# Two rearranged projection schedules, a bias addition and a scaling at other places, and two output projections ahead of the gate

## The edit

The two schedules get another order, and in five steps (one of the first group, four of the last) a projection is made in two halves: chunks 0 and 1 of its four in the step before, chunks 2 and 3 in its own step. GpSimd's four additions of the feed-forward's bias come behind its last split of attention outputs, its preparation of the gate's weights one step earlier. VectorE's four scalings of the second norm's first sequence go from group 14 to group 15, the last. Of the four output projections in the epilogue the first two are made ahead of the gate, each without its last chunk.

```diff
--- before.py
+++ after.py
@@ -765,8 +765,11 @@
     PROLOGUE = [("V", 0, 0), ("K", 0, 0), ("Q", 0, 0), ("V", 0, 1), ("K", 0, 1), ("Q", 0, 1)]
     NEXT = ["V0+", "K0+", "Q0+", "V1+", "K1+", "V2+"]
     MIDDLE = ["Q1", "K2", "Q2", "V3", "O0", "O1", "K3", "Q3", "O2", "O3"] + NEXT
-    FIRST = ["V2", "K2", "Q2", "V3", "", "", "K3", "", "Q3", ""] + NEXT
-    LAST = ["Q1", "K2", "Q2", "V3", "", "O0", "K3", "Q3", "", "O1", "", "O2", "", "O3", "", ""]
+    FIRST = ["V2", "K2", "", "V3", "", "Q2", "K3", "Q3", "", ""] + NEXT
+    LAST = ["Q1", "", "V3", "K2", "Q2", "O0", "K3", "Q3", "", "O1", "", "O2", "", "O3", "", ""]
+
+
+    HALVED = {0: (5,), GROUPS - 1: (2, 9, 11, 13)}
 
     def item_of(g, name):
         if not name:
@@ -776,6 +779,11 @@
 
     SCHEDULE = [[item_of(g, name) for name in
                  (FIRST if g == 0 else LAST if g == GROUPS - 1 else MIDDLE)] for g in range(GROUPS)]
+
+    def begun(g, step):
+
+        return SCHEDULE[g][step + 1] if step + 1 in HALVED.get(g, ()) else None
+
     EPILOGUE = [("O", GROUPS - 1, j) for j in range(T)]
     ORDER = PROLOGUE + [item for steps in SCHEDULE for item in steps if item] + EPILOGUE
     NUMBER = {item: n for n, item in enumerate(ORDER)}
@@ -823,7 +831,9 @@
     users = list(PROLOGUE)
     for g, steps in enumerate(SCHEDULE):
         for step, item in enumerate(steps):
-            users += ([item] if item else []) + [("T", *tile) for tile in turned_in(g, step)]
+            half = begun(g, step)
+            users += [half] if half else [item] if item and step not in HALVED.get(g, ()) else []
+            users += [("T", *tile) for tile in turned_in(g, step)]
             if g == GROUPS - 1 and step >= STEPS - 2:
                 users += [("X", 2 * (step - STEPS + 2) + e) for e in range(2)]
     users += EPILOGUE
@@ -1054,17 +1064,13 @@
                 me.after.pool_split(WEIGHT_GROUPS.index(g), step - 7)
             if g == WEIGHT_GROUPS[0] and step == 6:
                 me.after.pool_clear()
-            if g == GROUPS - 1 and step == 10:
+            if g == GROUPS - 1 and step == 9:
                 pool.wait_ge(proj_mm, made("K", g, 3))
                 me.after.pool_gate()
             if g >= GROUPS - 2 and step < T:
                 if step == 0:
                     pool.wait_ge(held.bo_loaded, 16)
                 add_bo(nc, held, g - GROUPS + 2, 0, [step])
-            if g == GROUPS - 1 and step in (9, 11, 13, 14):
-                if step == 9:
-                    pool.wait_ge(av_mm, TILES * g)
-                me.after.pool_first_bias((9, 11, 13, 14).index(step))
 
     def gpsimd_all():
         for t in range(LEAD):
@@ -1073,6 +1079,8 @@
             pool_group(g)
         for j in (PAIRS - 2, PAIRS - 1):
             split_out(GROUPS - 1, j)
+        for i in range(T):
+            me.after.pool_first_bias(i)
 
     me.gpsimd_all = gpsimd_all
 
@@ -1295,7 +1303,9 @@
             norm2.variance(nc, 0)
         if step == 12:
             norm2.inverse(nc, 0)
-        norm2.scale(nc, x2, x2, {12: [0], 13: [1, 2], 15: [3]}.get(step, []))
+
+    def norm_last(step):
+        held.norm2.scale(nc, held.x2[:, 0, :, :], held.x2[:, 0, :, :], {5: [0], 9: [1], 11: [2], 13: [3]}.get(step, []))
 
     def vector_group(g):
         last = g == GROUPS - 1
@@ -1322,6 +1332,8 @@
                 pt_lo_tile(*tile)
             if g == GROUPS - 2:
                 norm_first(step)
+            if last:
+                norm_last(step)
             if last and step == STEPS - 2:
                 me.after.turn_lo(0, 0, (0, 1), first_bank)
 
@@ -1450,13 +1462,12 @@
     def tensor_group(g):
         for step in range(STEPS):
             item, tiles = SCHEDULE[g][step], ahead(g, step)
-            if item:
-                project(item)
-                for tile in tiles:
-                    scores(*tile)
-            elif tiles:
-                scores(*tiles[0])
-                scores(*tiles[1])
+            if begun(g, step):
+                project(begun(g, step), range(K // 2))
+            elif item:
+                project(item, range(K // 2, K) if step in HALVED.get(g, ()) else range(K))
+            for tile in tiles:
+                scores(*tile)
             for tile in valued_in(g, step):
                 values(*tile)
             for tile in turned_in(g, step):
@@ -1488,12 +1499,11 @@
             tensor_group(g)
         for t in range(TILES - T - FLIPPED, TILES - FLIPPED):
             values(GROUPS - 1, t)
+        for item, t in zip(EPILOGUE[:2], range(TILES - FLIPPED, TILES)):
+            values(GROUPS - 1, t)
+            project(item, range(K - 1))
         pe.wait_ge(p_exp, TILES * GROUPS)
         me.after.gate(0, 0)
-        for t in range(TILES - FLIPPED, TILES):
-            values(GROUPS - 1, t)
-        for item in EPILOGUE[:2]:
-            project(item, range(K - 1))
         for item in EPILOGUE[:2]:
             project(item, [K - 1])
         me.after.turn_logits(0)
```

## The program it belongs to

```python
x = layernorm(x + attn(x, W))                       # one head, width 512, upper triangle
q, k, v = x @ Wq + bq, ctx @ Wk + bk, ctx @ Wv + bv # 16 heads of 64
att = softmax((q * scale) @ k.T)                    # scale = 1 / sqrt(8)
x = layernorm(x + (att @ v) @ Wo + bo)
scores = softmax(x @ W_gate)                        # 7 logits; w = top two, normalised, then summed
x = layernorm(x + x @ W_shared.T + w * (x @ W_expert.T) + bias)
```

## The kernel as it stood

| what | before |
|---|---|
| median of three runs | 1884.81 us |
| lowest, highest | 1884.73, 1887.82 us |
| the profiled execution's own time | 1884.64 us |
| its span | 1882.7 us |
| TensorE (PE) busy | 1851.0 us, 98% |
| VectorE (DVE) busy | 1573.8 us, 84% |
| ScalarE (ACT) busy | 1160.6 us, 62% |
| GpSimd (POOL) busy | 1041.9 us, 55% |
| PE in the chain that ended last | 89% |

### Profiler output for the unedited kernel

The page is one execution under the profiler, slowest core; times in us unless marked ns, Lnnn a source line. Parts: engine busy times, 40 slices in busy tenths (PEclk is TensorE's granted clock), DMA queues, the critical chain, the costliest instruction groups (busy, mean ns, idle before and its releaser), DMA issues.

```text
span 1882.7 us, 28845 instructions
## 1 busy us (share of the span) xinstructions
PE 1851.0 (98%) x8863; PEld 1528.0 (81%) x8863; DVE 1573.8 (84%) x3386; ACT 1160.6 (62%) x2461; POOL 1041.9 (55%) x1108
## 2 busy tenths in 40 slices
PE   9999999989999999999999999999999999999998
PEld 8888888768888888888888888888888877678887
DVE  6676666789898998999889898998989999858887
ACT  5444555567777676777767777777777766622221
POOL 2322234146567775665666565565666666736773
PEclk9999999999999999999999999999999999999999
DMA  5777787875858777585785957667486776412121
GB/s 224 274 290 278 282 305 277 319 251 184 262 167 299 227 248 231 150 268 168 236 268 165 303 151 254 209 194 238 147 267 208 229 235 197 142 67 86 59 81 67
DMA packets 200920, 400.39 MB, mean 213 GB/s; under 512 B 18112, under 2 KB 82112, under 8 KB 198592
## 3 DMA queue, kind: packets, MB, share of 16 engines
q1 hardware_dynamic: 164720, 329.08, 53.2%
q10 hardware_dynamic: 36048, 69.48, 11.2%
HBM read 211.31 MB, written 88.08 MB: 159 GB/s over the span
## 4 chain that ended last, share of the span: by engine, by line
PE 89%; DVE 6%; POOL 2%; DMA 2%; ACT 1%; issue 1%; ACTq 0%; POOLq 0%; DVEq 0%
PE a_proj L1407 17%; PE a_turned L1407 16%; PE a_av L1446 11%; PE a_score L1420 11%; PE a_proj L48 9%; PE a_proj L1832 5%; PE a_av L1832 5%; PE a_score L48 3%; PE a_av L48 3%; PE a_turned L1430 3%; PE a_proj L1430 2%; DVE all_negmax L1224 1%; DVE c_squares L1280 1%; DMA all_second_buffer<-x1T_scratch 1%; PE a_score L1807 1%
## 5 line engine op out<-in xcount | busy, mean ns | idle before, releaser
L1010 POOL TENSOR_SCALAR c_prob<-c_prob,all_rden 128x512 f32<-128x512 f32 x512 | 351.9, 695 | 498.4 <-DVE all_rden L1230 498.3
L1090 ACT ACTIVATE c_prob<-a_score,all_negmax 128x512 f32<-128x512 f32 x512 | 347.7, 684 | 196.6 <-DVE all_negmax L1224 193.5
L1224 DVE TENSOR_REDUCE all_negmax<-a_score 128x1 f32<-128x512 f32 x512 | 328.9, 684 | 97.4 <-PE a_score L1420 97.3
L1017 POOL TENSOR_TENSOR c_landing<-c_landing,c_flip_hi 128x512 fp32r<-128x512 f32 x250 | 317.8, 1292 | 4.0 <-ACT c_flip_hi L1140 4.0
L1280 DVE STREAM_TRANSPOSE c_squares<-c_prob 128x256 f32<-128x256 f32 x500 | 291.8, 622 | 3.3 <-POOL c_prob L1010 3.1
L1420 PE MATMUL a_score<-c_ks,c_qs 128*128 128x512 f32 x1024 | 278.2, 393 | 9.5 <-ACT c_prob L1090 9.4
L1420 PEld LDWEIGHTS a_score<-c_ks,c_qs 128*128 128x128 f32 x1024 | 190.6, 188 | 55.1 <-issue 9.4
L1446 PE MATMUL a_av<-c_pt,c_vs 128*128 128x512 f32 x512 | 159.4, 393 | 0.0
L343 POOL TENSOR_SCALAR s_prob<-s_prob,s_rden 128x512 f32<-128x512 f32 x32 | 22.2, 693 | 228.3 <-DVE s_rden L515 228.3
L1140 ACT CAST c_flip_hi<-c_landing 128x512 fp32r<-128x512 f32 x250 | 143.3, 625 | 1.7 <-issue 1.6
L1407 PE MATMUL a_proj<-all_third_buffer,all_first_buffer 128*128 128x512 f32 x564 | 141.8, 400 | 0.6 <-DVE c_ks L1249 0.6
(11 more groups left out here) (230 smaller groups left out, 4023.3 us busy)
## 6 DMA issues: line engine op xcount, KB each, us to landing
c_landing<-c_squares SPq DMA_DIRECT2D x500, 128.0 KB, 2.7
c_wk<-wk_scratch SPq DMA_DIRECT2D x64, 512.0 KB, 3.7
c_wq<-wq_scratch SPq DMA_DIRECT2D x64, 512.0 KB, 4.6
c_ks<-c_ks SPq DMA_DIRECT2D x128, 256.0 KB, 3.6
all_first_buffer<-ctxT_scratch ACTq DMA_DIRECT2D x60, 512.0 KB, 8.1
all_second_buffer<-x1T_scratch ACTq DMA_DIRECT2D x60, 512.0 KB, 6.9
ctxT_scratch<-s_csp SPq DMA_DIRECT2D x8, 2048.0 KB, 7.4
c_y<-y_steps_scratch SPq DMA_DIRECT2D x16, 1024.0 KB, 5.6
```

Source lines behind the costliest of these rows:

```text
L1010: nc.gpsimd.tensor_scalar(prob[:, n % 2, i, :], prob[:, n % 2, i, :], rden[:, n % 2, i:i + 1], 1.0, ALU.mult, ALU.mult).then_inc(p_ready, 1)
L1017: nc.gpsimd.tensor_tensor(whole, as_f32(whole), by_square(as_f32(flip_hi_part[:, k, :])), ALU.subtract).then_inc(flip_lo, 1)
L1090: nc.scalar.activation(prob[:, n % 2, i, :], spsum[:, i % 2, :], ACT.Exp, bias=negmax[:, n % 2, i:i + 1], scale=1.0, accum_out=den[:, n % ...
L1224: nc.vector.tensor_reduce(negmax[:, n % 2, i:i + 1], spsum[:, i % 2, :], AX.X, ALU.max, negate=True).then_inc(smax, 1)
```

## A guess before measuring

TensorE bounds the body of cross attention, but at both ends it waits, and the change was to shorten those waits. Terms 2.5 + 3.5 + 3.5 = 9.5 us gave 1875.3 us, range 1870 to 1881.

## Measured

New time over old: 0.9963, so close to no change.

| | before | after |
|---|---|---|
| median of seven runs | 1884.73 us | 1877.74 us |
| lowest, highest | 1882.55, 1887.82 us | 1877.02, 1880.21 us |
| ratio, with its 95% interval | | 0.9963 [0.9951, 0.9975] |
| the profiled execution's own time, its span | 1884.64, 1882.7 us | 1877.74, 1875.7 us |

A forecast was written before the change was run, and what follows sets the result against it.

The forecast's parts named there:

- the first group's schedule: First group of cross attention: reordered projections fill steps where TensorE waits for exponentials, 2.5 us saved net.
- the last group: Last group of cross attention: bias additions behind GpSimd's last split and halved projections cut TensorE's waits, 3.5 us saved.
- the order in the epilogue: End of the last group: two output projections ahead of the gate remove its 2.66 us wait and some slow pace, 3.5 us.
- 3.85 us behind the last values: Epilogue: GpSimd's final pair ends 3.85 us after the last values, so the gate just covers the output projections' last chunk.
- Net: 2.5 us: First group: about 3 us back before K3; the 1.35 us context wait moves earlier, hidden by steps 8 and 9's waits.
- Of 7.6 us I expect 3.5 back: Last group: of TensorE's waits, 5.5 us for GpSimd's subtraction and 2.1 us for exponentials, 3.5 us come back.
- the 2 MB expert load ahead of the squares: Slower case, SyncE's queue: each head after head 1 waits for this load, 12 us lost, 1887 us; chance of slower 0.04.
- take a little: Last group: the four scalings VectorE now does there take a little of the 3.5 us gain; no size given.

## Looking back

### Why the prediction was right on the time and wrong in two of its three terms

I forecast 9.5 us less (1875.3 us, range 1870 to 1881): 2.5 us from the first group's schedule, 3.5 us from the last group, 3.5 us from the order in the epilogue. Measured were 7.0 us less, 1877.74 us. The direction and the range were right, but by luck in part: one term was right, two failed, and a gain in group 14 that I had not seen made up for some of what they lacked.

**The main cause of the gain is the order in the epilogue.** Before, the feed-forward's gate stood directly behind the values and waited 2.66 us for VectorE's low parts; two output projections without their last chunk now fill that time. Alone on the kernel before, this part gave 1880.7 us against 1884.8 us, 4.1 us of the 7.0. I said 3.5 us. The mechanism was as forecast; I undersized the pace. Behind the wait the gate ran 2.73 us and now runs 1.98 us, and four value matmuls that started every 0.43 us now start every 0.23 us: 0.75 + 0.8 + 2.66 is 4.2 us of the 4.4 us by which the stretch is shorter in the trace. The granted clock over 1654 to 1660 us before was 0.90, in the changed kernel 1.00:

```profile
1654.00:1660.00 6.00, 3.34 (x12) 2.43 (x12) 2.82 (x5) 2.11 (x4) 1.16 (x1) 0.90 0.00 0
```

```profile
1654.00:1660.00 6.00, 6.00 (x27) 4.79 (x26) 1.59 (x3) 1.27 (x2) 2.94 (x3) 1.00 0.00 0
```

The last chunk needs GpSimd's last split of attention outputs. I placed it 3.85 us behind the last values; it ended at 1658.96 us (1657.67 + 1.29), and the chunk's first matmul stands at 1659.02 us with no wait. That step held by a hair.

**First group: 2.5 us forecast, nothing measured.** With the old first schedule put back alone the kernel took 1878.0 us, the same as with the new (1877.7 us). I expected 3 us back before the third K projection, and the empty steps 8 and 9 to hide the wait for context by waits of their own. Both came in part: the K projection started at 388.63 us instead of 390.90 us (1.7 us earlier, counted from each kernel's first scores), and the 2.1 us of waits for context went. The failed step is "Net: 2.5 us", in two ways. First, it took the waits of steps 8 and 9 for a cover and not for a loss: they are 1.24 and 0.91 us where 0.20 and 0.18 us stood, and TensorE starts the first V projection of the next group at 407.99 us, before at 407.52 us. Its waits for exponentials in this stretch are 5.2 us, as before (5.3 us). What was left of the gain was the context wait alone: the scores behind that V projection came at 410.84 us instead of 413.10 us.

Second, I followed this gain to the next wait and not to the one behind it. Two steps later the next group's first Q projection needs x, whose pieces come over DMA engines that are full, and in five of the six profiles with the load of y in its place it starts between 421.4 and 421.8 us, whichever the schedule (423.2 us in the sixth). With SyncE's load of y, the 1 MB to which the output projections are added, and of the output bias four steps later and all else as changed, it starts at 418.9 us and the kernel takes 1874.8 us; with the old first schedule as well it starts at 419.1 us and the kernel takes 1875.8 us. The Trainium skill says, on the page DMA: Bandwidth & Descriptors, section Issuing engines are not separate DMA queues, that transfers run on the same 16 DMA engines and interleave whichever engine issued them. The trace agrees: beside SyncE's y load of 1 MB the slowest of ScalarE's x pieces flies 11.0 us, without it 6.9 us (median 7.1 and 5.8 us).

**Last group: 3.5 us forecast, 0.1 us measured.** I said that TensorE waits 7.6 us there, mostly for a GpSimd that is nearly full and has bias additions between its tiles, and that 3.5 us would come back once they left and the halved projections spread TensorE's work. From the scores of step 15 of group 14 to the last row of values TensorE took 81.33 us before and 81.28 us after. The failed step is "Of 7.6 us I expect 3.5 back": it priced GpSimd by its busy share and not by what the chain of waits holds of the moved work. In the kernel before that chain does run through GpSimd from 1630.26 to 1645.00 us, but only 0.95 us of the gate's preparation and 0.77 us of a bias addition stand in it (start us, us, what):

```profile
1632.91 0.47 POOL f_G L1623
...
1637.91 0.77 POOL f_z L1637
...
1643.66 1.29 POOL c_landing L1017
```

In the changed kernel it runs through VectorE until 1639 us, in step after step, with ScalarE's exponential between, and reaches GpSimd only for the last subtraction. Two of the scalings that were moved into this group stand in it, 0.53 and 0.83 us:

```profile
1623.88 0.53 DVE all_x L120
...
1632.19 0.83 DVE all_x L120
...
1633.66 0.62 ACT c_prob L1098
...
1637.12 0.61 DVE all_negmax L1232
...
1640.00 1.28 POOL c_landing L1027
```

So the tiles of step 14 were ready 1.2 us earlier (70.10 us after those scores, before 71.28 us), and not 3.5. And the 1.2 us were lost behind the wait: TensorE, which came to step 14 early, waited 2.27 us in one piece instead of 0.91 us, the granted clock over the next 6 us was 0.72 instead of 1.00, and the way to its next matmul on such tiles took 9.38 us instead of 8.25 us. With both old schedules put back and no projection in halves the kernel took 1878.1 us, the same again; there the tiles were ready after 70.65 us, TensorE waited 0.93 us for them, and the clock stayed at 1.00.

That the chain through VectorE is the limit is read from the trace and not shown by a run. The one run that took work from VectorE in this group, with the scalings put back in group 14, does not settle it: it fell 2.4 us behind the changed kernel early in the stretch, by a wait of 1.53 us and slow pace behind it, and made up 2.2 us later, 1.1 us of them by full pace behind step 14. The bias additions at their old places with the scalings in the last group were not tried, so how much of the 1.2 us is due to each part of the change stays open. What I named as the way to a slower kernel, the 2 MB expert load ahead of the squares, did not come: their median flight in this stretch is 2.6 us before and after.

**Group 14: nothing forecast, 1.5 to 2.8 us measured.** Three steps of it took 2.76 us less than before, and 1.54 us less than with the scalings put back. I wrote only that the scalings would "take a little" of the last group's gain, and never priced what they free where they left. VectorE's timeline of the kernel before has it (GpSimd's next to it):

```profile
1559.64 1.24 DVE L104 TENSOR_TENSOR all_norm_t<-all_norm_t,all_norm_variance 128x4 f32<-128x4 f32 x1
...
1562.17 1.47 DVE L120 TENSOR_SCALAR all_x<-all_x,all_norm_mean,all_norm_r 128x512 f32<-128x512 f32 x1
1563.56 1.27 DVE L1224 TENSOR_REDUCE all_negmax<-a_score 128x1 f32<-128x512 f32 x2
```

```profile
1559.58 1.28 POOL L1033 TENSOR_TENSOR c_op<-c_osum,c_op 128x512 fp32r<-128x512 f32 x1
1560.82 2.54 POOL L1017 TENSOR_TENSOR c_landing<-c_landing,c_flip_hi 128x512 fp32r<-128x512 f32 x2
```

The first scaling, 1.47 us, stands right ahead of the maxima at 1563.56 us for which ScalarE's exponentials and TensorE's next scores wait: 1.98 us there, 0.62 us in the changed kernel, and in the profile before also slow pace behind it. With the scalings put back alone the wait of 1.98 us came back and the kernel took 1879.3 us instead of 1877.7 us; the 95% intervals of these two overlap, so the wait is the firmer sign. All the work that was moved on GpSimd and VectorE, with the old schedules, gave 6.4 us together with the epilogue's new order, and that order alone 4.1 us.

### What to carry to other kernels

A step saved ahead of a transfer is worth only what the next transfers allow: follow it past the first wait to each load that is already in flight, and look at the DMA share there. Price the relief of a nearly full engine by what the chain of waits holds of the moved work, not by the busy share (1.7 us here, where I expected 3.5), and ask which engine the chain goes through next. When work is moved, price the place that it leaves as carefully as the place that it goes to, and try the smallest part of an edit alone: here some ten lines in the epilogue gave more than half, and the rewritten schedules nothing that could be measured.

### What the runs showed of the hardware

- TensorE's pace behind a wait is not fixed by the wait. Behind 1.98 us of waiting at the same place the granted clock over the next 6 us was 0.72 in the kernel before and 1.00 with the scalings put back. Between these two the same three steps took 19.46 and 18.24 us, so the pace cost 1.2 us, nearly as much as the wait. The wait at step 14 of the last group was followed by 0.72 in the changed kernel (2.27 us of waiting) and by 1.00 with the first schedule back and the y load later (2.28 us); from there to the next such matmul it took 9.38 and 8.43 us.
- VectorE's short instructions stretched to the end of GpSimd's. In the rows above a VectorE TENSOR_TENSOR on 128x4 elements took 1.24 us: it ended at 1560.88 us, GpSimd's 128x512 TENSOR_TENSOR, which had started 0.06 us ahead of it, at 1560.86 us. One of the same shape at 1537.88 us took 0.17 us. The scaling behind took 1.47 us beside GpSimd's next pair; in the last group two scalings took 0.62 us each. The page SBUF — State Buffer of the Trainium skill, section SBUF: two separate sides, says that the two engines share one pair of ports and that, where a VectorE instruction has two inputs in SBUF and GpSimd's reads SBUF too, whichever starts first holds the pair for its whole instruction while the other blocks. The trace agrees for this instruction, with the ends at 1560.86 and 1560.88 us.
- With the DMA share at 1.06 (410 to 416 us in the profile with the first schedule back) the engines moved 401 GB/s, counting copies within the core:

```profile
410.00:416.00 6.00, 5.02 (x14) 3.70 (x15) 3.45 (x9) 2.88 (x9) 2.31 (x3) 0.72 1.06 401
```
